# Spreading the routes of a mixture of experts by broadcast DMAs instead of TensorE, with the routing chain a quad ahead

## The edit

The matrix of ones and the eight spreading matmuls of a quad are gone. The route, no longer split in halves, is turned on TensorE, copied by ScalarE and stored to DRAM (`routes`); SyncE loads it back in 16 broadcast DMAs per quad, each one expert's 512 values to 64 rows, into a ring of eight pieces. POOL multiplies silu(gate) by the piece in place (`scale`), and VectorE makes one product per block instead of two. The low halves of even blocks are made on POOL, of odd ones on VectorE. The layer norm of the tokens moves to ScalarE (a shift made on POOL), and it, its transposes and the logits run two quads ahead; top-2 and the route run one quad ahead. In the last body of attention the first two quads' layer norm, the split of the experts' weights and the first routing are woven in between the pairs, and the sum over heads of the last pair is moved forward. Cut here: the low halves as `hid_low` has them, the copies of the normalised tokens, the stores of the output.

```diff
+            def route_ready(quad):
+                sp.wait_ge(route_stored, 16 * (quad + 1))
+            def load_spread(quad, n):
+                for a in range(2):
+                    sp.dma_start(ring[a * MID:(a + 1) * MID, n, :],
+                                 routes[bass.ds(quad, 1), 2 * n + a, :].to_broadcast([MID, QT])
+                                 ).then_inc(spread_in[n], 16)
...
+            def quad_body(quad, first):
+                route_ready(quad + 1)
+                for n in range(8):
+                    if n == 6 and not first:
+                        store_out(quad - 1)
+                    sp.wait_ge(scaled, 8 * quad + n + 1)
+                    load_spread(quad + 1, n)
+            sp.wait_ge(ffn_lo_made, 4)
+            route_ready(0)
+            for n in range(8):
+                load_spread(0, n)
+            quad_body(0, True)
+            with sp.Fori(1, QUADS - 1) as quad:
+                quad_body(quad, False)
+            store_out(QUADS - 2)
+            store_out(QUADS - 1)
...
                     late = last and s >= 1
+                    if last and s == 1:
+                        split_ctx(group + 1, 1 - parity, i + parity)
                     if not (last and s == 3):
                         halves = (0,) if late else (0, 1)
                         shift(pair + 1, (s + 1) % 2, halves)
+                        if last and s == 1:
+                            weight_low(0)
+                        if last and s == 2:
+                            weight_low(2)
                         normalise(pair + 1, (s + 1) % 2, halves)
+                        if last and s == 1:
+                            weight_low(1)
                     if r == 0 and not last:
                         split_ctx_t(group + 2, parity, i + 1)
                     if s == 2 and not last:
                         deviations(i + 1)
-                    if r == 1 and not first:
+                    if last and s == 3:
+                        pool.wait_ge(scores_done, 2 * PAIRS)
+                        nc.gpsimd.memset(route_fill, 0.0).then_inc(route_filled, 1)
+                    if r == 1 and not first and not last:
                         deviation2(group - 2)
-                    if r == 1 and not (last and parity == 1):
+                    if r == 1 and not last:
-                    if last and s == 1:
...
+                    if last and s == 3:
+                        weight_low(3)
...
+            def scale(quad, n):
+                pool.wait_ge(spread_in[n], 32 * (quad + 1))
+                pool.wait_ge(silu_made, BLOCKS * quad + n + 1)
+                nc.gpsimd.tensor_tensor(sg[:, n % 3], sg[:, n % 3], ring[:, n, :], ALU.mult).then_inc(scaled, 1)
...
+            def quad_body(quad, first, ahead):
+                for n in range(BLOCKS):
+                    if n < BLOCKS - 1:
+                        scale(quad, n)
+                    if n % 2 == 1:
+                        hid_low(quad, n - 1)
+                    if n in (3, 4, 5, 6) and first:
+                        deviation2(GROUPS - 7 + n)
+                    if n == BLOCKS - 1:
+                        hid_low(quad, n)
+                        if ahead:
+                            x2_low(quad + 2)
             x2_low(0)
...
+            x2_low(1)
+            quad_body(0, True, True)
+            with pool.Fori(1, QUADS - 2) as quad:
+                quad_body(quad, False, True)
+            quad_body(QUADS - 2, False, False)
+            quad_body(QUADS - 1, False, False)
...
+                    if last and s == 3:
+                        pe.wait_ge(attn_copied, group - 1)
+                        add_heads(1 - parity, range(8 * r, 8 * r + 8))
...
+                    if last and s == 2:
+                        logits(0, key_bank[0])
                     if last and s == 3:
                         pe.wait_ge(masked, 2 * PAIRS)
-                        turn_x2(0, score_bank[1])
+                        turn_x2(1, x2_bank, xn2)
+                        turn_attn(GROUPS - 2, acc[:, GT:2 * GT])
...
-                    if not (first and parity == 0):
+                    if not (first and parity == 0) and not (last and s == 3):
...
+                    if last and s == 1:
+                        pe.wait_ge(keys_copied, 8 * GROUPS)
+                        turn_x2(0, key_bank[0], xn2_first)
...
-            def up(quad, n):
+            def gate_up(quad, n, ahead=True):
                 hi = x2_hi[:, bass.ds(quad, 1), :].rearrange("p a t -> p (a t)")
                 lo = x2_lo[:, bass.ds(quad, 1), :].rearrange("p a t -> p (a t)")
-                q = n % 2
-                step_no = BLOCKS * quad + n
-                if n < BLOCKS - 1:
-                    at_least(pe, prod_made, step_no - 1 if n > 1 else step_no - 2)
-                if isinstance(quad, int) and quad == 0 and n == 0:
-                    pe.wait_ge(r_lo_made, 4 * PAIRS - 3)
                 if n == BLOCKS - 1:
-                    at_least(pe, hid_made, 8 * quad + n - 1)
-                    three(spread_bank[q][:], wg_hi[:, n, :], wg_lo[:, n, :], hi, lo).then_inc(gate_done, 1)
+                    if ahead:
+                        pe.wait_ge(route_copied, quad + 2)
+                    three(route_bank[:], wg_hi[:, n, :], wg_lo[:, n, :], hi, lo).then_inc(gate_done, 1)
                     return
+                q, bank_free = n % 2, BLOCKS * quad + (n - 1 if n >= 2 else n - 2)
+                if n == 0:
+                    pe.wait_ge(x2_lo_made, quad + 1)
+                at_least(pe, silu_made, bank_free if n != 1 else BLOCKS * quad - 1)
                 three(gate_bank[q][:], wg_hi[:, n, :], wg_lo[:, n, :], hi, lo).then_inc(gate_done, 1)
-                at_least(pe, hid_made, 8 * quad + n - 1)
-                three(up_bank[q][:], wu_hi[:, n, :], wu_lo[:, n, :], hi, lo)
-            def spread(quad, n):
-                q = n % 2
-                if n == 0:
-                    pe.wait_ge(route_copied, quad + 1)
-                    pe.wait_ge(sel_made, 1)
-                    at_least(pe, prod_made, BLOCKS * quad)
-                nc.tensor.matmul(spread_bank[q][:], sel[:, n, :], route_t, start=True, stop=True
-                                 ).then_inc(up_done, 1)
+                at_least(pe, prod_made, bank_free if n != 1 else BLOCKS * quad - 1)
+                three(up_bank[q][:], wu_hi[:, n, :], wu_lo[:, n, :], hi, lo).then_inc(up_done, 1)
...
+            def quad_body(quad, first, ahead):
                 for n in range(BLOCKS):
-                    if n == 0:
-                        pe.wait_ge(x2_lo_made, quad + 1)
+                    gate_up(quad, n, ahead > 0)
+                    if first and n == 0:
+                        pe.wait_ge(r_lo_made, 4 * PAIRS)
+                        pe.wait_ge(attn_copied, GROUPS - 1)
+                        pe.wait_ge(x2_made, GROUPS - 1)
+                        add_heads(1, range(HEADS // 2))
+                        turn_route(0, route_bank)
+                        add_heads(1, range(HEADS // 2, HEADS))
+                        logits(1, x2_bank)
                     if first and n == 1:
-                        spread(quad, n)
-                        continue_first(quad)
-                        continue
-                    up(quad, n)
-                    if first and n == 0:
-                        rest_of_attention()
-                        up(quad, 1)
-                        turn_route(0, score_bank[0])
-                    elif n == 0:
-                        turn_route(quad, misc)
-                    elif n < BLOCKS - 1:
-                        spread(quad, n)
+                        pe.wait_ge(x2_made, GROUPS - 1)
+                        turn_attn(GROUPS - 1, acc[:, GT:2 * GT])
                     if n >= LAG:
                         down(quad, n - LAG)
                     elif not first:
                         down(quad - 1, BLOCKS - LAG + n)
-                    if n == 0:
-                        spread(quad, n)
-                    if n == 1 and not last:
-                        turn_x2(quad + 1, misc)
-                    if n == 2 and not last:
-                        logits(quad + 1, misc)
+                    if n == 4 and ahead >= 1:
+                        turn_route(quad + 1, route_bank)
                     if n == 5 and not first:
-                        turn_y(quad - 1, last)
...
+                        turn_y(quad - 1)
+                    if n == 7 and ahead == 2:
+                        pe.wait_ge(logit_made, quad + 2)
+                        turn_x2(quad + 2, x2_bank, xn2)
+                    if n == 8 and ahead == 2:
+                        logits(quad + 2, x2_bank)
...
+            def layer_norm2(quad, into):
+                act.wait_ge(rstd2_made, 2 * quad + 2)
+                if not isinstance(quad, int) or quad >= 2:
+                    act.wait_ge(x2t_done, quad)
+                for k in range(4):
```

(144 more changed lines are left out.)

183 lines of the change are left out of this document (69 added, 114 removed).

## What the kernel has to compute

```python
# x: (64, 64, 128), ctx: (64, 64, 128); 16 heads of 64; 16 experts of width 64, 2 of them per token
x = x + cross_attention(layernorm(x), ctx, ctx, mask, causal)   # softmax(q k / 8) v, @ Wo.T + bo
t = layernorm(x)                                                # 4096 tokens of 128
scores = sigmoid(t @ gate_w.T)                                  # (4096, 16)
w, idx = top_k(scores, 2)
route = scatter(idx, 2.5 * w / (w.sum(-1) + 1e-20))             # 0 for experts not chosen
g, u = t @ w_gate[e], t @ w_up[e]                               # every expert, every token
routed = sum over e of route[:, e] * ((silu(g) * u) @ w_down[e])
shared = (silu(t @ ws_gate) * (t @ ws_up)) @ ws_down
x = x + routed + shared
```

## Where the time went without the edit

| what | value |
|---|---|
| time, median of 3 (lowest to highest) | 564.86 us (564.54 to 565.03) |
| the profiled execution: time, span | 563.87 us, 562.0 us |
| TensorE matmuls, busy | 529.4 us (94%) |
| VectorE | 454.1 us (81%) |
| ScalarE | 327.0 us (58%) |
| POOL | 319.0 us (57%) |
| moved by DMA | 16.62 MB, 30 GB/s |

### One profiled run, no edit

One profiled execution on the slowest core, in us unless ns is written; L12 is line 12 of the kernel. 1 busy time (PEld: TensorE's weight loads), 2 busy tenths in 40 slices (PEclk: granted clock), 3 DMA queues, 4 the chain that ended last, 5 costly groups with the idle time before them and its releaser, 6 DMA issues.

```text
span 562.0 us, 11119 instructions
## 1 busy us (share of the span) xinstructions
PE 529.4 (94%) x3388; PEld 420.3 (75%) x3388; DVE 454.1 (81%) x1062; ACT 327.0 (58%) x599; POOL 319.0 (57%) x314
## 2 busy tenths in 40 slices
PE   7989999999999999999999984898999999999996
PEld 4767787887887887877878854786878777787774
DVE  5699887887888878878878888669797797977865
ACT  2657666666656756756666654534645546455463
POOL 2646657647647656656666644635645556455551
PEclk9999999999999999999999998799999999999999
DMA  8041011011001101101100300000000000000001
GB/s 256 18 149 38 2 38 39 6 33 37 17 20 37 32 5 37 37 0 37 37 0 28 119 1 1 1 1 1 0 20 0 19 19 0 19 0 19 19 0 39
DMA packets 10502, 16.62 MB, mean 30 GB/s; under 512 B 1714, under 2 KB 5874, under 8 KB 10354
## 3 DMA queue, kind: packets, MB, share of 16 engines
q1 hardware_dynamic: 9840, 15.05, 8.5%
q10 hardware_dynamic: 642, 1.32, 0.7%
HBM read 14.27 MB, written 2.10 MB: 29 GB/s over the span
## 4 chain that ended last, share of the span: by engine, by line
PE 70%; DVE 17%; issue 6%; ACT 3%; POOL 2%; DVEq 1%; DMA 1%; ACTq 0%; POOLq 0%
PE bank L438 14%; PE bank L440 14%; PE bank L439 14%; PE bank L479 9%; PE bank L499 8%; PE bank L488 5%; DVE keys L1216 4%; PE bank L691 2%; DVE picked L1193 1%; DVE r_lo L938 1%; PE bank L529 1%; PE bank L537 1%; DVE craw L1228 1%; DVE marked L1188 1%; PE bank L459 1%
## 5 line engine op out<-in xcount | busy, mean ns | idle before, releaser
L412 POOL TENSOR_TENSOR r_lo<-keys,r_hi 128x512 fp32r<-128x512 f32 (+1 forms) x69 | 89.4, 1300 | 85.4 <-ACT r_hi L767 85.4
L938 DVE TENSOR_TENSOR r_lo<-bank,r_hi 128x512 fp32r<-128x512 f32 x128 | 79.4, 682 | 35.3 <-ACT r_hi L767 35.3
L767 ACT ACTIVATE r_hi<-bank 128x512 fp32r<-128x512 f32 (+1 forms) x136 | 70.8, 602 | 63.0 <-PE bank L499 53.3
L342 POOL TENSOR_TENSOR probs<-probs,inv 128x512 f32<-128x512 f32 x62 | 64.5, 1061 | 74.8 <-DVE inv L1035 74.8
L334 POOL TENSOR_TENSOR probs<-probs,row_max 128x512 f32<-128x512 f32 x62 | 64.8, 1045 | 49.2 <-DVE row_max L1019 49.2
L438 PE MATMUL bank<-ct_hi,m_hi 128*128 128x256 f32 x256 | 76.3, 298 | 0.7 <-POOL ct_lo L315 0.7
L767 ACT ACTIVATE keys<-bank 128x512 f32<-128x512 f32 x128 | 72.7, 591 | 6.8 <-PE bank L440 4.8
L438 PE MATMUL bank<-r_hi,b_hi 128*128 128x256 f32 x256 | 73.8, 288 | 0.0
L439 PE MATMUL bank<-r_hi,b_lo 128*128 128x256 f32 x256 | 73.3, 286 | 0.0
L440 PE MATMUL bank<-r_lo,b_hi 128*128 128x256 f32 x256 | 73.1, 286 | 0.0
L440 PE MATMUL bank<-ct_lo,m_hi 128*128 128x256 f32 x256 | 72.5, 283 | 0.0
(11 more groups left out here) (139 smaller groups left out, 1284.7 us busy)
## 6 DMA issues: line engine op xcount, KB each, us to landing
craw<-in_ctx SPq DMA_DIRECT2D x32, 128.0 KB, 2.8
ctr<-in_ctx_t SPq DMA_DIRECT2D x16, 128.0 KB, 2.3
xt<-in_x_t SPq DMA_DIRECT2D x16, 128.0 KB, 2.4
out_x<-craw SPq DMA_DIRECT2D x8, 256.0 KB, 2.0
xall<-in_x SPq DMA_DIRECT2D x1, 1536.0 KB, 7.1
keys<-in_w_gate SPq DMA_DIRECT2D x1, 576.0 KB, 3.4
keys<-in_wk ACTq DMA_DIRECT2D x2, 256.0 KB, 4.7
keys<-in_wq SPq DMA_DIRECT2D x2, 256.0 KB, 4.1
```

Of the source, the lines that this page charges most:

```text
L342: nc.gpsimd.tensor_tensor(part, part, inv[:, 8 * half:8 * half + 8].unsqueeze(2).to_broadcast([P, 8, SEQ]), ALU.mult).then_inc(probs_made, 1)
L412: nc.gpsimd.tensor_tensor(hid_lo[0:rows, at], hid[0:rows, at], hid_hi[0:rows, at], ALU.subtract).then_inc(hid_lo_made, 1)
L767: copy = lambda dst, src: nc.scalar.activation(dst, src, ACT.Copy)
L938: sub = lambda dst, a, b: nc.vector.tensor_tensor(dst, a, b, ALU.subtract)
```

## Timing with the edit

Slower: a run takes 4.8% more time than it did.

The changed kernel takes 591.74 us (590.84 to 593.03, 4 runs) against 564.7 us beside it on the same chip: a ratio of 1.048, 95% interval 1.046 to 1.0501. It is 27 us slower; the forecast was 544 us.

The account below looks back on a forecast made before the run. TensorE was taken to bound the experts' stage: 2.7 us gained per quad times 7.5 quads is 20 us, plus 1 us at the join; 564.9 - 20 - 1 = 543.9 us, predicted 544, range 536 to 553 us (8 in 10).

Parts of the forecast that it names:

- What bounds the stage is TensorE, and eight matmuls, 1.84 us, go: Experts' stage: TensorE sets the pace; removing eight route-spreading matmuls per quad, 0.23 us each, saves 1.84 us.
- The wait for the route, 1.13 us, goes, since the chain ends four blocks before the route is needed: Experts' stage, per quad: TensorE's 1.13 us wait for the split route should go, the routing chain ending four blocks earlier.
- About 0.3 us per quad for waits: Experts' stage: allowance of some 0.3 us per quad for silu, POOL and VectorE in series ahead of TensorE's bank.
- POOL has 18.1 us of work in a quad and that fits: Experts' stage: POOL's 14 operations per quad at 1.290 us make 18.1 us, which fits in about 20.5 us.
- The broadcast isn't on the path after the first quad: Experts' stage: each broadcast piece is loaded a quad ahead, so after the first quad nothing of it is on TensorE's path.
- At the join, gain and cost are equal; count 1 us: Join of the two stages: reordering gains against added work and first-quad memory trip; estimated gain 0 to 3 us, counted 1.
- The stated way to the other side: Experts' stage: POOL's waits hold up every bank, quad over 24 us, 4 us exposed at start, about 573 us; slower 0.04.

## Looking back

### Why the prediction was wrong

**What made the kernel slower.** TensorE takes its jobs in the order in which the program issues them, and the change put two of them where their inputs can't be ready: the next route's transposes at block 4, while VectorE makes that route only behind its product of block 3, and the logits at the end of block 8, while ScalarE copies their input only behind the shared expert's silu and two high halves. TensorE waits 2.3 to 2.6 us and 1.6 to 1.9 us there in each quad. With only these two jobs moved later (the route's from block 4 to 6, the logits' from block 8 to block 0 of the next quad) the kernel took 567.06 us instead of 591.74: 24.7 us of the loss of 27 us. Alone the first move gave 10.1 us, the second 14.6 us. The cost came in two forms. Per quad TensorE's idle time rose from 1.13 to 4.95 us, and its mean granted clock fell from 1.00 to 0.93, with stretches at 0.50 (1.2 GHz) behind some of the gaps, five in four quads. At 0.93 about 2 x 0.07 x 28.45 = 4.0 us of a quad run at half rate, which costs an estimated 2.0 us. Moving the route's transposes alone left the idle time (5.30 us), cut it in smaller gaps, and gained by the clock (0.98): most of the 2.6 us came back as a wait of 1.8 us for VectorE's product of block 3, on which the route had waited too.

**"What bounds the stage is TensorE, and eight matmuls, 1.84 us, go."** Right as far as the matmuls: with the clock back at 0.98 to 1.00, TensorE was busy 21.2 to 21.6 us per quad instead of 22.36, a drop of 0.7 to 1.2 us where 1.84 us were counted in places. But a saving on the engine that sets the pace counts only while it isn't made to wait.

**"The wait for the route, 1.13 us, goes, since the chain ends four blocks before the route is needed."** This is the step that failed. The piece of the chain behind the transpose (copy, store, load, product) got four blocks of room; the piece ahead of it (VectorE's route to TensorE's transpose) got one block on TensorE, and VectorE's work ahead of the route took 2.6 us longer than that. It was looked at from the user of the route in the next quad, and not from TensorE's place in the queue. The wait became 2.6 us.

**"About 0.3 us per quad for waits."** Measured: 4.95 us of idle time. The logits' place, directly behind the transposes that feed them, with ScalarE's queue in between, was not priced at all.

**"POOL has 18.1 us of work in a quad and that fits."** The amount was right (74.32 us in four quads, 18.6 us each), the conclusion half right. In one quad the next quad's first product was ready at 451.75 us and started at 454.81, 3.1 us later, behind the shared expert's low half, whose input came at 452.3 us, and the low half of the tokens. With both of TensorE's jobs moved and this low half and that of the tokens put behind the next quad's products, the kernel took 561.76 us, 5.3 us less and 0.4% below the kernel before.

**"The broadcast isn't on the path after the first quad."** Right for the change as made: with one row loaded in place of 64 after the first quad, 1/64 of the bytes, the kernel took 592.86 us against 591.74. The broadcast's trip was exposed in the first quad only, where 5.7 us pass from the route's copy to the first product.

**"At the join, gain and cost are equal; count 1 us."** The reordered pairs brought the first experts' matmul forward by 361.11 - 354.70 = 6.4 us. The first quad lost more than that: waits of 1.68, 4.42 and 2.40 us and half clock after them; its sum came 6.1 us later than before. With TensorE's two jobs moved the first sum came at 410.14 us, level with before (410.52).

**The stated way to the other side** was a quad over 24 us, because POOL nine tenths full holds up the banks, and 573 us. The direction was right and got a chance of 0.04; the mechanism was another, since POOL was busy for two thirds of a quad and the first waits were TensorE's own.

**What stays open.** The best order tried has a quad of 95.10 / 4 = 23.8 us, not 20.5. There a wait of 1.77 us per quad for the product of block 3 is left, where VectorE does a low half and 2.5 us of routing steps first. Spreading these steps over other blocks gave 568.38 us, worse by 6.6 us, though four steady quads took 95.27 us, the same: most of the loss came in the first two quads, where TensorE waited 3.30 us for the route and the clock fell. How much of the waits behind VectorE is due to POOL was not tested. In one quad of the changed kernel a low half took 1.15 us where 0.69 is usual, the last marking step 1.15 where its shortest took 0.19, and an addition 0.61 where it takes 0.16 alone: an estimated 1.9 us, from these rows, in which VectorE stood beside a busy POOL. Whether POOL's product can be had at 20.5 us per quad in any order was not settled.

### What to carry to other kernels

When a dependent chain is taken "a stage ahead", check each link at the place where the in-order queue of the busiest engine meets it: the producer must be ready there, not only before the final use. A wait of 2 us on TensorE costs more than 2 us where the granted clock falls behind it, which here it did after some gaps and not after others, so read the clock of the stretches after each gap. Moving work to an engine with idle time needs its queue order checked as well as its sum: an instruction whose input is late holds up everything behind it.

### What the runs showed of the hardware

**Gaps and the clock.** With one gap of 1.1 us per quad the granted clock stayed at 1.00 over four quads. With gaps of 1.6 to 1.9 and 2.6 us in a quad it went to 0.50 for some 3 us after TensorE had taken up work again, from 451 to 454 us in one quad, although the engine was busy in between. That happened five times in four quads with eight such gaps. With gaps of 1.8 us alone, three in a quad (the route's transposes moved), it happened once in four quads, and with gaps of at most 0.9 us, but for one of 1.7 us (both jobs of TensorE moved, the low halves on POOL moved and VectorE's routing steps spread), not at all. The Trainium skill, "TensorE: Matmul & The Clock Gate", section "A second HAM failure mode: psum-queue depth-cycling", tells of a kernel whose many short idle times between groups of matmuls make the clock swing between its two levels; this trace agrees, with stretches at 0.50 between stretches at 1.00 and 0.93 as the mean over four quads.

**VectorE beside POOL.** The addition on 128 x 4 numbers takes 0.16 us by its median before, 0.62 us after and 2.47 us in the kernel with TensorE's two jobs and POOL's low halves moved and VectorE's routing steps spread over other blocks (rows of that tile: the durations are least, median, greatest in ns). Before:

```profile
L1190 DVE TENSOR_SCALAR best_sum<-best_sum x8: 157/160/1995, 364.4 to 530.5; 128x4 f32<-128x4 f32 x8
```

After:

```profile
L1220 DVE TENSOR_SCALAR best_sum<-best_sum x8: 154/620/624, 358.4 to 548.0; 128x4 f32<-128x4 f32 x8
```

With the routing steps spread:

```profile
L1224 DVE TENSOR_SCALAR best_sum<-best_sum x8: 161/2469/2501, 358.2 to 526.1; 128x4 f32<-128x4 f32 x8
```

It ends when POOL's instructions end. The Trainium skill, "SBUF — State Buffer", section "SBUF: two separate sides", says that VectorE, in some of its modes or with two inputs in SBUF, and GpSimd (POOL) share a pair of ports, held by one of them for a whole instruction while the other blocks. By that rule such small steps on VectorE should stand where POOL is idle, and the trace agrees: 2.49 us beside 2.53 us of POOL's work. Here the addition sat out two instructions of POOL in a row, not one. The products that read a bank of PSUM stayed at 0.63 to 0.69 us throughout.
